# Loads of xn^T tile by tile, and the transposes of nx in the middle of a job

**Profiler page.** How to read it: one execution, slowest core, us unless ns; L and a number is a source line. 1 busy time by engine, 2 the same in 40 slices (tenths; PEclk the granted TensorE clock), 3 DMA queues, 4 the chain that set the end, 5 groups by cost and what they waited for, 6 DMA issues and landing times.

```text
span 1472.9 us, 20136 instructions; the slowest of 8 cores (1459.6 to 1472.9 us)
## 1 busy us (share of the span) xinstructions
PE 1430.1 (97%) x7600; PEld 697.2 (47%) x7600; DVE 679.2 (46%) x1104; ACT 394.4 (27%) x480; POOL 192.6 (13%) x218
## 2 busy tenths in 40 slices
PE   6999998999999999999999999999999999999998
PEld 2445454544444444444454654444444444554443
DVE  0056766558886146666652401266720122550046
ACT  0036555523333223434342410031101001420100
POOL 3011111100000023333321000011100001110010
PEclk9999999999999999999999999999999999999999
DMA  9977999745453167696559974697677447996793
GB/s 142 170 188 244 251 251 259 244 149 180 146 182 122 68 217 231 200 317 225 205 180 334 317 260 150 146 186 266 218 257 255 174 172 131 230 303 249 152 182 123
DMA packets 84062, 304.84 MB, mean 207 GB/s; under 512 B 6912, under 2 KB 31616, under 8 KB 69248
## 3 DMA queue, kind: packets, MB, share of 16 engines
q0 software_dynamic: 23264, 117.48, 32.0%
q1 hardware_dynamic: 33824, 135.73, 28.8%
q10 hardware_dynamic: 26880, 50.34, 9.9%
HBM read 270.01 MB, written 75.50 MB: 235 GB/s over the span
## 4 chain that ended last, share of the span: by engine, by line
PE 85%; DMA 7%; issue 2%; DVE 2%; ACT 2%; POOL 0%; ACTq 0%; DVEq 0%; POOLq 0%; SPq 0%
PE pspool L865 15%; PE pspool L760 15%; PE pspool L846 15%; PE pspool L806 15%; PE pspool L736 12%; PE pspool L713 7%; PE pspool L698 2%; DMA pool<-wq 2%; PE pspool L672 2%; DMA nxS<-pool 2%; DMA pool<-qpS 1%; DMA pool<-fker 1%; PE pspool L824 1%; ACT pool L886 1%; PE pspool L785 1%
## 5 line engine op out<-in xcount | busy, mean ns | idle before, releaser
L806 PE MATMUL pspool<-pool 128*128 128x512 bf16 (+1 forms) x1152 | 236.5, 367 | 1.5 <-DMA pool<-qpS 1.5
L865 PE MATMUL pspool<-pool 128*128 128x512 bf16 x1024 | 229.8, 379 | 0.0
L736 PE MATMUL pspool<-pool 128*128 128x512 bf16 x1024 | 226.5, 381 | 0.0
L760 PE MATMUL pspool<-pool 128*128 128x512 bf16 x1024 | 223.6, 379 | 0.0
L846 PE MATMUL pspool<-pool 128*128 128x512 bf16 (+3 forms) x1152 | 218.4, 352 | 0.0
L713 PE MATMUL pspool<-pool 128*128 128x512 bf16 x768 | 171.8, 382 | 0.4 <-ACT pool L900 0.4
L806 PEld LDWEIGHTS pspool<-pool 128*128 128x128 bf16 x1152 | 112.3, 98 | 122.0 <-issue 1.9
L1148 DVE TENSOR_SCALAR_CACHE_REDUCE pool<-pspool 128x512 f32<-128x512 f32 x56 | 38.7, 691 | 267.0 <-PE pspool L806 267.0
L846 PEld LDWEIGHTS pspool<-pool 128*128 128x128 bf16 x1152 | 109.0, 98 | 109.8 <-issue 0.2
L736 PEld LDWEIGHTS pspool<-pool 128*128 128x128 bf16 x1024 | 100.5, 98 | 117.1 <-issue 2.2
L760 PEld LDWEIGHTS pspool<-pool 128*128 128x128 bf16 x1024 | 99.6, 98 | 117.3
(11 more groups left out here) (84 smaller groups left out, 1034.0 us busy)
## 6 DMA issues: line engine op xcount, KB each, us to landing
pool<-xnS SPq DMA_DIRECT2D x36, 1024.0 KB, 10.4
pool<-wv POOLq DMA_DIRECT2D x24, 1024.0 KB, 14.0
pool<-xnTo SPq DMA_DIRECT2D x20, 1024.0 KB, 6.4
pool<-xnTx SPq DMA_DIRECT2D x20, 1024.0 KB, 9.0
pool<-xo SPq DMA_DIRECT2D x16, 1024.0 KB, 10.5
pool<-fker POOLq DMA_DIRECT2D x16, 1024.0 KB, 7.0
pool<-xx POOLq DMA_DIRECT2D x16, 1024.0 KB, 7.7
pool<-xo POOLq DMA_DIRECT2D x16, 1024.0 KB, 15.6
```

What stands on the lines that cost most here:

```text
L736: p = t.matmul(chunk3(m.bank(b), 128), u.m[c][:, 128 * e:128 * e + 128], chunk3(u.xnT[G % 2], E)[:, :, 128 * c:128 * c + 128], start=c == ...
L760: p = t.matmul(m.bank(b), u.nxl[n % 4][:, 128 * c:128 * c + 128], u.nk[:, E * c + 512 * f:E * c + 512 * f + 512], start=c == 0, stop=c == ...
L806: p = t.matmul(chunk3(m.bank(bk, 256 if half else 512), 128), lhs, rhs, start=c == 0, stop=c == NCH - 1)
L865: p = t.matmul(m.bank(bk), u.pv[g % 2][:, 512 * c + 128 * j:512 * c + 128 * j + 128], wv[:, 512 * c:512 * c + 512], start=c == 0, stop=c = ...
```

**Timings so far.**

| | us |
|---|---|
| time, median of 3 runs | 1474.93 (1474.67 to 1475.01) |
| profiled execution: its own time | 1474.39 |
| profiled execution: span of the slowest core (core 1) | 1472.9 |
| spans of all cores | 1459.6 to 1472.9 |
| TensorE busy | 1430.1 (97%) |
| VectorE busy | 679.2 (46%) |
| ScalarE busy | 394.4 (27%) |
| copies of transposes, line 886: 96 of 1023 ns | 93.0 |

**Computes.**

```python
xn = _layernorm(x, axis=-1)                     # x: 4 x 4096 x 2048, f32
K, Q, V = xn @ Wk.T, xn @ Wq.T, xn @ Wv.T       # 2048 x 2048 weights
scores = Q @ K.T / sqrt(2048)                   # causal mask, softmax
attn = round(softmax(scores) @ V, 4 digits)
xq, kq, bq = fake_quant of xn by row, of kernel by column, of bias    # 8 bits
ffn = fake_quant(relu(xq @ kq + bq)) by row
return x + attn + ffn
```

**Patch.** A load of xn^T for one group (4 tiles, 2 MB, one transfer) becomes four transfers of one tile. Those of group 0 are issued behind the stores of xn tiles 10 to 13, those of group 1 together at the end of M, those of groups 2 and 3 three Q' jobs apart. The transposes of nx move from behind the last matmul of a job to behind its eighth, and ScalarE copies them before it evicts that job.

```diff
-    def load_xnT(G):
-        q.wait_ge(s.xto, 64 * (G + 1))
-        q.dma_start(out=chunk3(u.xnT[G % 2], E), in_=d.xnTo[4 * G:4 * G + 4].rearrange("t p k -> p t k")
-                    ).then_inc(s.xnT[G % 2], 16)
+    def load_xnT(G, t):
+        q.dma_start(out=u.xnT[G % 2][:, E * t:E * t + E], in_=d.xnTo[4 * G + t]).then_inc(s.xnT[G % 2], 16)
...
-        if n == 10:
+        if 10 <= n < 14:
             q.wait_ge(s.pA, 48)
-            load_xnT(0)
+            q.wait_ge(s.xto, 64)
+            load_xnT(0, n - 10)
     q.wait_ge(s.pA, 64)
-    load_xnT(1)
+    q.wait_ge(s.xto, 16 * NT)
+    for t in range(4):
+        load_xnT(1, t)
     for G in (2, 3):
-        q.wait_ge(s.pB, 16 * (G - 1))
-        load_xnT(G)
+        for t in range(4):
+            q.wait_ge(s.pB, 16 * (G - 1) + 3 * t)
+            load_xnT(G, t)
...
@@ tensor_program, M jobs 16 to 63
-        p.then_inc(s.pA, 1)
+            if c == NCH - 1:
+                p.then_inc(s.pA, 1)
+            if c == 7 and i - 2 in XN_JOB:
+                n = XN_JOB.index(i - 2)
+                t.wait_ge(s.anx, n + 1)
+                transpose_tile(u.nxb, 4 * n + 2)
         copied[b] = m_evicted(i)
-        if i - 2 in XN_JOB:
-            n = XN_JOB.index(i - 2)
-            t.wait_ge(s.anx, n + 1)
-            transpose_tile(u.nxb, 4 * n + 2)
...
@@ scalar_program, the same jobs
-        if i >= 16 or i % 2 == 0:
-            (evict job i)
         if i - 2 in XN_JOB:
             (copy the transposes of nx, store them)
+        if i >= 16 or i % 2 == 0:
+            (evict job i)
```

More of the change, by code:

```diff
@@ L730, in tensor_program @@
         if e == 0:
-            t.wait_ge(s.xnT[G % 2], 16 * (G // 2 + 1))
+            t.wait_ge(s.xnT[G % 2], 64 * (G // 2 + 1))
         for c in range(NCH):
@@ L907, in scalar_program @@
             a.dma_start(out=d.nxS[n], in_=u.nxT).then_inc(s.nxs, 16)
+        if i >= 16 or i % 2 == 0:
+            q, e = A_JOBS[i]
+            a.wait_ge(s.pA, i + 1)
+            a.activation(u.m[e][:, 512 * q:512 * q + 512], m.bank(i % 8 if i < 16 else i % 6), AF.Copy
+                         ).then_inc(s.aM, 1)
         if i in XN_JOB:
```

**Predicted.** The prediction took TensorE, 97% busy, to bound the kernel, so only its small idle stretches could be won: 8.5 + 5 = 13.5 us less, giving 1461.5 us, range 1455 to 1469.

**Effect.** Change in run time: -0.56%.

With the change the kernel took 1466.3 us (median of 6, 1463.94 to 1469.27), before 1474.97 us: a ratio of 0.9944, 95% interval 0.9930 to 0.9957, or 8.3 us less (6.3 to 10.3).

A forecast was written before the change was run, and what follows sets the result against it.

The forecast's parts named there:

- the place of the transposes: M jobs: with eight matmuls between the two sets of transposes, 8.5 of 9.8 us of TensorE's waits go.
- the bursts of 2 MB: Loads of xn^T delay an FFN-kernel transfer; TensorE waits 4.5 us for column maxima; smaller pieces remove 5 of 6.1 us.
- the slow job: After the longer wait for column maxima, a job takes 5.22 us where one takes 3.62: 1.6 us more.
- the copy waits: M jobs: TensorE waits for ScalarE's copies of transposes, 9.8 us in 17 pieces of at most 1.3; 8.5 counted as gone.
- I count 0: Wait for ScalarE's cast of nx, 3.8 us: smaller loads help, but transposes need it 1.8 us earlier; no gain counted.
- this pause and the slow job: Cast wait of 3.53 us in one piece, then a job of 5.30 for 3.62 us: 5.4 us together, gain 0.

**Why the prediction was right, and where its sum was wrong.**

The main cause of the measured gain, 8.3 us, is the loads in M and Q', not the place of the transposes, for which the prediction counted 8.5 of its 13.5 us. With the loads of xn^T cut into tiles and nothing else changed the kernel took 1466.72 us, a ratio of 0.9944 to the kernel before, the same as the whole change (1466.3 us, 0.9944). With the transposes of nx in the middle of a job and the old loads it took 0.9993 of the time before (0.9977 to 1.0009), no difference that the runs can tell.

- That the bursts of 2 MB hold TensorE up in Q' was right. TensorE's waits for column maxima went from 2.2 us, mean of the cores, to none, and Q' from 227.8 to 224.6 us on every core alike. The size was wrong: 5 us were counted, from the profiled slowest core, and 3.2 us came in the mean. That core's Q' took 231.2 us, the longest of the eight, and fell by 6.7 us; another core is the slowest in another execution. (The 1.6 us counted for the slow job also compared two views: in the timeline a job takes 5.30 us there for 3.62, in the chain 5.22 for 3.45, so 1.7 or 1.8.)
- That moving the transposes takes the copy waits away was right too: 9.3 us before, 2.6 after, where the prediction counted 8.5 of 9.8 as gone. The time did not follow, by the next step.
- The step that failed is "I count 0" for the cast of nx. The prediction named the cost, that the cast is asked for 1.8 us earlier, and then set it off against the smaller loads. Measured, the loads alone did away with every cast wait (3.5 us to 0), and the earlier place put 7.6 us back. With the place alone, the cast waits rose to 11.8 us while the copy waits fell to 1.5: one wait turned into another. So the place was worth, in M, 0.9 us alone and 2.4 us on top of the loads, not 8.5. In the time of the slowest core neither can be told from nothing.
- What the prediction overlooked in M is the first load, in the same stretch as the stores of transposed tiles. Cut alone into four tiles, each issued behind a later store and so spread over some 31 us, it made the kernel 5.2 us faster (0.9965, interval 0.9950 to 0.9979). Before, the 2 MB load took 19.8 us to land, ScalarE stood 6.53 us for a store that it needed done, the cast ended that much later, and TensorE waited 3.53 us and then ran a slow job, 5.30 us for 3.62. The prediction named this pause and the slow job (5.4 us together; the 3.8 and 1.68 us of its rows are 5.5) and gave them no gain.
- Why the cast was late in the middle of a job was not in the prediction at all: ScalarE works in order, and ahead of the copies it stood for up to 5.0 us at a square root that needs VectorE's statistics. With that root moved behind the copies the cast waits fell from 7.6 to 0.7 us and the kernel took 1461.16 us (0.9907, interval 0.9883 to 0.9931). The Trainium skill, "PSUM — Partial Sum Buffer", section "Engine vs sequencer instructions", says that ScalarE's queue is a strict FIFO; the trace agrees: transposes that TensorE had behind it at 120.77 us were copied from 123.03 us on, after the root at 122.45 us.
- That the time came to lie in the range is in part luck: the errors of the sum cancel in part. The place was counted at 8.5 us and gave 2.4 of M on top of the loads, 6.1 too many; Q' was counted at 5 and gave 3.2, 1.8 too many; the first load was counted at 0 and M fell by 3 with the loads alone (211.7 to 208.9). From 13.5 us that leaves about 8.5, and 8.3 were measured; 1466.3 us lies within the range of 1455 to 1469.

What stays open: by the means over the cores, the place gives 2.4 and 2.7 us of M (without and with the later root), differences of two means that are each good to about 1 us; in the time of the whole kernel the intervals overlap. The spans of all eight cores, averaged over all the executions that the ratios use, agree with the small size. On one chip the mean span is 1466.7 us before, 1460.3 with the loads alone, 1466.8 with the place alone and 1455.1 with the whole change and the later root, 11.6 less than before. On another chip the loads with the later root, but without the place, gave 9.3 less (1467.4 to 1458.1). So the place is worth about 2.3 us there, good to about 1 us.

Part of what the later root gave in casts came back in copy waits (2.6 to 5.9 us). In the trace these stand where ScalarE waits for the store of the quantised tile before it can copy the next into the same buffer; whether a second buffer would take them away was not tried. Nor was it tried whether the first load helps by its smaller pieces or by their being issued later and apart, since both were changed together. That cutting the loads in Q' adds to the time of cutting the first shows in the column maxima (1.5 us of waits with the first alone, none with all) and in Q' (226.3 to 224.6 us), but the intervals of the two times overlap.

**What to carry to other kernels.**

When an instruction is moved earlier on the engine that bounds the kernel, look up for every wait in front of it when its releaser ended, not only how long the wait was: a wait that is not in the list may lie tenths of a microsecond from being one. A large load that nothing waits for is not free: look which small stores and loads share its stretch, and whether an engine working in order stands behind one of them. When such waits are gone, ask which buffer the engine comes to next: here it was the one that the store of the quantised tile still held. And size a gain from all cores, since the slowest core of the profile shows its own bad luck too.

**What was not expected of the hardware.**

- Cutting the 2 MB load did not make its parts quick. In the same stretch of M, 209 to 245 us, a tile of 512 KB took 15.8 us to land on core 6 after the change (median of 3) and 13.6 on core 1 (median of 4), where the whole 2 MB before took 18.9 and 19.8 us. What changed is that the store of a tile of xn no longer kept ScalarE waiting: 4.6 to 7.5 us on each core before, at most 0.4 after. Whether the smaller size or the later issue did that is not shown.
- TensorE's granted clock after the long pause, from the windows of core 1 before the change (window, length, busy time and instructions, granted clock, DMA share, GB/s):

```profile
230.00:234.00 4.00, 4.00 (x20) 1.00 1.01 223
234.90:238.40 3.50, 0.00 (x0) 1.00 0.97 367
239.30:244.40 5.10, 5.10 (x19) 0.67 1.04 268
245.40:252.00 6.60, 6.60 (x33) 1.00 1.02 290
```

  After 3.5 us of nothing the mean clock of the next 5.1 us was 0.67, between the two levels of 1.2 and 2.4 GHz, so about two thirds of it at the lower; then it was full again. The job in it took 5.30 us where others take 3.62, 1.7 us on top of the pause. Behind a pause of 1.58 us after the change (core 1), eight matmuls took 1.89 us, as elsewhere. But the same kernel also has slow jobs. On core 0 a pause of 1.98 us is followed by eight matmuls in 3.44 us, at a mean granted clock of 0.51 (222.95 to 226.10 us), so nearly all of it at the lower level; on core 6 an equal pause is followed by eight in 1.89:

```profile
221.89 1.23 PE L674 MATMUL pspool<-pool 128*128 128x128 bf16 x16 [1.98 <-ACT pool L896]
222.91 3.44 PE L715 MATMUL pspool<-pool 128*128 128x512 bf16 x8
```

```profile
224.27 1.05 PE L674 MATMUL pspool<-pool 128*128 128x128 bf16 x16 [1.98 <-ACT pool L896]
225.16 1.89 PE L715 MATMUL pspool<-pool 128*128 128x512 bf16 x8
```

  So a wait can cost more than its own length, and its length alone does not tell whether it does.
